# Self attention's tail in a hand-written order, two plain float32 expert pairs instead of four, and a sigmoid made of an exponential

### What is the reference?

```python
...
        scores = jnp.einsum('bqhd,bkhd->bhqk', q, k) / jnp.sqrt(jnp.float32(HD))
        causal = jnp.tril(jnp.ones((S, S), dtype=bool))
        scores = jnp.where(causal[None, None], scores, jnp.float32(-1000000000.0))
        attn = jax.nn.softmax(scores, axis=-1)
        o = jnp.einsum('bhqk,bkhd->bqhd', attn, v).reshape(B, S, NH * HD) @ Wo
        x = resid + o
        resid = x
        h = _rmsnorm(x, ln2_w)
        t = h.reshape(-1, H)
        T = t.shape[0]
        router_scores = jax.nn.sigmoid(t @ Wr)
        _, idx = jax.lax.top_k(router_scores + expert_bias[None, :], TOPK)
        w = jnp.take_along_axis(router_scores, idx, axis=1)
        w = w / jnp.sum(w, axis=-1, keepdims=True)
        wfull = jnp.zeros((T, E), jnp.float32).at[jnp.arange(T)[:, None], idx].set(w)
        g = jnp.einsum('th,ehi->tei', t, Wg)
        u = jnp.einsum('th,ehi->tei', t, Wu)
        act = jax.nn.silu(g) * u
        moe = jnp.einsum('tei,te,eih->th', act, wfull, Wd)
        shared = jax.nn.silu(t @ Wsg) * (t @ Wsu) @ Wsd
        return resid + (moe + shared).reshape(B, S, H)
...
```

### Which lines change?

Four things are done.

1. The regular slots of self attention end one pair earlier (15 slots instead of 22), and what is left of the last pairs is written out by hand on each engine, in an order of its own. The splits of the first expert pairs, which stood in slots 15, 17 and 19, come out of that stretch: two of ScalarE's stand behind its copy of the next to last and of the last quad's values, and their `lo` parts and that of the shared expert go to GpSimd behind its last normalisation. The last two quads of values go to two PSUM banks of their own.
2. `WHOLE` holds the expert pairs 2 and 4 instead of 3, 6, 9 and 12. The pairs 3 and 5 to 15 are split within the expert steps, from step 0 on, instead of eight pairs from step 2 on.
3. The router's sigmoid is computed as 1 / (1 + exp(-x)): ScalarE's exponential, then an addition and a reciprocal on VectorE. The sigmoid table is no longer loaded; the table of Silu is loaded right behind the exponential.
4. The weights of the chosen experts (`weights1`) are computed behind the first hidden rows instead of before them, and the plain float32 rows (`gained_whole`) behind the first Silu.

```diff
--- before.py
+++ after.py
@@ -60,7 +60,7 @@
 LOADS = 20
 LATE = [CHUNK[f"moe1_{_i}"] for _i in range(9, 15)]
 LATE_RING = 6 * FFN_CHUNK
-WHOLE = [CHUNK[k] for k in ("dense0", "dense1", "moe1_3", "moe1_6", "moe1_9", "moe1_12")]
+WHOLE = [CHUNK[k] for k in ("dense0", "dense1", "moe1_2", "moe1_4")]
 HI = [1 + sum(i not in WHOLE for i in range(j)) for j in range(len(SIZES))]
 def ring_places(chunks, size_of_ring):
     places, freed, at, owner = {}, {}, 0, {}
@@ -91,8 +91,8 @@
     kind, i = ROPE[u][0], int(ROPE[u][1:])
     return ("rope_lo" if kind == "k" else "q_tr"), i + 1
 LO_POOL = [CHUNK[k] for k in (
-    "xkv", "xq", "xo", "k", "v", "q0", "q1", "q2", "q3", "q4", "o0", "q6", "o2", "o4", "o6", "shared", "moe1_1", "moe1_5",
-    "moe1_10", "moe1_14")]
+    "xkv", "xq", "xo", "k", "v", "q0", "q1", "q2", "q3", "q4", "o0", "q6", "o2", "o4", "o6", "shared", "moe1_0",
+    "moe1_1", "moe1_5", "moe1_7", "moe1_9", "moe1_11", "moe1_13")]
 LO = []
 for _j in range(len(SIZES)):
     _sem = "whole" if _j in WHOLE else "lo_pool" if _j in LO_POOL else "lo_dve"
@@ -101,8 +101,8 @@
              13: "xq", 14: "xo"}
 X_SPLITS = {3: "k", 5: "v", 7: "q0", 9: "q1"}
 S_SPLITS = {1: "q4", 2: "q5", 3: "o0", 4: "q6", 5: "o1", 6: "q7", 7: "o2", 8: "o3", 9: "o4", 10: "o5", 11: "o6",
-            12: "o7", 13: "shared", 15: "moe1_0", 17: "moe1_1", 19: "moe1_2"}
-F1_SPLITS = {_i: f"moe1_{_i + 3}" for _i in range(2, E1 // 2 - 3)}
+            12: "o7", 13: "shared"}
+F1_SPLITS = {0: "moe1_3", **{_c - 4: f"moe1_{_c}" for _c in range(5, E1 // 2)}}
 IN_TURN = 3
 F0_CHUNKS = [f"dense{_i}" for _i in range(I0 // (2 * P))] + [f"moe0_{_i}" for _i in range(E0 // 2)]
 DENSE_CHUNKS = I0 // (2 * P)
@@ -266,7 +266,8 @@
         X_SLOTS = len(X_UNITS) + X_LAG_V
         LAG_T = 3
         K1_AT = 1
-        S_SLOTS = range(2 * (NQ - 1) + WO_AT + 1)
+        S_TAIL = PAIRS - 1
+        S_SLOTS = range(S_TAIL)
         X_QUERIES = {OWN: (5, 6), 1 - OWN: (7, 6)}
         X_VALUES, X_OUT = {OWN: 5, 1 - OWN: 6}, {OWN: 7, 1 - OWN: 4}
         X_SCORES = (0, 1, 4)
@@ -285,7 +286,7 @@
             p = slot - lag
             return [p] * (0 <= p < PAIRS - 1) + [PAIRS - 1] * (p == PAIRS - 2)
         def values_bank(q):
-            return 7 if q == NQ - 1 else 4
+            return {NQ - 2: 7, NQ - 1: 6}.get(q, 4)
         block = ctx.enter_context(nc.Block())
         @block.sync
         def _(sp):
@@ -382,21 +383,28 @@
             rope_add(ROPE.index("q0"))
             split_lo("q3")
             rope_add(ROPE.index("q1"))
+            def normal_pair(p):
+                pool.wait_ge(s["rc"], p + 1)
+                pool.tensor_tensor(prob[p % 4], prob[p % 4],
+                                   rec[:, p % 4, :].rearrange("p (e o) -> p e o", o=1).to_broadcast([P, 2, S]),
+                                   ALU.mult).then_inc(s["pn"], 1)
             for slot in S_SLOTS:
-                for p in pairs_at(slot, 2):
-                    pool.wait_ge(s["rc"], p + 1)
-                    pool.tensor_tensor(prob[p % 4], prob[p % 4],
-                                       rec[:, p % 4, :].rearrange("p (e o) -> p e o", o=1).to_broadcast([P, 2, S]),
-                                       ALU.mult).then_inc(s["pn"], 1)
+                if slot >= 2:
+                    normal_pair(slot - 2)
                 split_lo(S_SPLITS.get(slot - 2), (1,))
                 if slot == K1_AT + 4:
                     rope_add(ROPE.index("k1"))
                 q = quad_at(slot, Q_AT + 1)
                 if q is not None:
                     rope_add(ROPE.index(f"q{q}"))
-                split_lo(S_SPLITS.get(slot - 1), (0,))
+                if slot < S_TAIL - 1:
+                    split_lo(S_SPLITS.get(slot - 1), (0,))
+            for p in range(S_TAIL - 2, PAIRS):
+                normal_pair(p)
+            split_lo("shared")
+            split_lo("moe1_0")
             rstd(st[:, 3, OWN:T])
-            for c in range(3, E1 // 2):
+            for c in range(1, E1 // 2):
                 split_lo(f"moe1_{c}")
         @block.scalar
         def _(act):
@@ -588,38 +596,50 @@
                     act.wait_ge(s["pv"], p // 2 - 1)
                 copy(prob_t[p // 2 % 2][0][:, :, 2 * (p % 2):2 * (p % 2) + 2, :],
                      bank(2 + p % 2).rearrange("p (t e c) -> p t e c", t=T, e=2), s["phi"])
+            def o_hi(q):
+                act.wait_ge(s["pv"], q + 1)
+                if q >= 2:
+                    act.wait_ge(s["wo_mm"], q - 1)
+                copy(o_t[q % 2][0], bank(values_bank(q)).rearrange("p (h c) -> p h c", h=QUAD), s["ohi"])
             for slot in S_SLOTS:
                 if slot == 0:
                     exponentials(0)
-                elif 1 < slot <= PAIRS:
+                elif slot > 1:
                     exponentials(slot - 1)
                 q = {0: 1, 1: None}.get(slot, quad_at(slot, QT_AT + 1))
                 if q is not None:
                     q_hi(q)
                 q = quad_at(slot, PV_AT + 1)
                 if q is not None:
-                    act.wait_ge(s["pv"], q + 1)
-                    if q >= 2:
-                        act.wait_ge(s["wo_mm"], q - 1)
-                    copy(o_t[q % 2][0], bank(values_bank(q)).rearrange("p (h c) -> p h c", h=QUAD), s["ohi"])
-                for p in pairs_at(slot, LAG_T):
-                    phi(p)
+                    o_hi(q)
+                if slot >= LAG_T:
+                    phi(slot - LAG_T)
                 if slot == K1_AT + 5:
                     k_hi(1)
-                if slot == S_SLOTS.stop - 2:
-                    act.activation(table_dump[:, 2:3], ident[:, 0:1], ACT.Sigmoid).then_inc(s["warmed"], 1)
                 split_hi(S_SPLITS.get(slot))
-            act.wait_ge(s["warmed"], 4)
+            exponentials(PAIRS - 2)
+            phi(PAIRS - 4)
+            exponentials(PAIRS - 1)
+            phi(PAIRS - 3)
+            o_hi(NQ - 3)
+            phi(PAIRS - 2)
+            phi(PAIRS - 1)
+            o_hi(NQ - 2)
+            split_hi("moe1_0")
+            o_hi(NQ - 1)
+            split_hi("moe1_1")
             act.wait_ge(s["res_ready"], 1)
             square(n[:, OWN, :], 3, OWN)
             act.wait_ge(s["tr_norm"], 6)
             gained_hi(xt_b, bank(4), GAIN_LN2, slice(0, P))
-            split_hi("moe1_4")
             act.wait_ge(s["logits"], 2)
-            act.activation(bank(6, E1, 2 * E1), bank(6, 0, E1), ACT.Sigmoid).then_inc(s["route_a"], 1)
-            act.wait_ge(s["xt_lo"], XT_MOE1)
-            gained_whole(bank(4), GAIN_LN2, P)
-            ffn("f1", ACT.Silu, F1_SPLITS)
+            act.activation(bank(6, E1, 2 * E1), bank(6, 0, E1), ACT.Exp, scale=-1.0).then_inc(s["route_a"], 1)
+            act.activation(table_dump[:, 2:3], ident[:, 0:1], ACT.Silu).then_inc(s["warmed"], 1)
+            def whole_rows(i):
+                if i == 0:
+                    act.wait_ge(s["xt_lo"], XT_MOE1)
+                    gained_whole(bank(4), GAIN_LN2, P)
+            ffn("f1", ACT.Silu, F1_SPLITS, whole_rows)
         @block.tensor
         def _(pe):
             def product3(o, lhs, rhs, start=True, stop=True, passes=SPLIT3, skip=True):
@@ -905,7 +925,7 @@
                 last.then_inc(s["sc"], 1)
             def weighted_values(q):
                 pe.wait_ge(s["plo"], 2 * q + 2)
-                if 0 < q < NQ - 1:
+                if 0 < q < NQ - 2:
                     pe.wait_ge(s["olo"], q)
                 g = q * QUAD * G // NH
                 for t in range(T):
@@ -929,20 +949,27 @@
                 if q is not None:
                     form(q)
             for slot in S_SLOTS:
-                if slot < PAIRS:
-                    scores(slot)
-                for p in pairs_at(slot, LAG_T):
-                    probabilities_t(p)
+                scores(slot)
+                if slot >= LAG_T:
+                    probabilities_t(slot - LAG_T)
                 stage(Q_AT, queries, slot)
                 stage(QT_AT, query_transposes, slot)
                 if slot == K1_AT:
                     keys(1)
-                if slot < 2 * (NQ - 1) + PV_AT:
-                    stage(WO_AT, quad_out, slot)
-                    stage(PV_AT, weighted_values, slot)
-                else:
-                    stage(PV_AT, weighted_values, slot)
-                    stage(WO_AT, quad_out, slot)
+                stage(WO_AT, quad_out, slot)
+                stage(PV_AT, weighted_values, slot)
+            scores(PAIRS - 1)
+            probabilities_t(PAIRS - 4)
+            quad_out(NQ - 4)
+            probabilities_t(PAIRS - 3)
+            weighted_values(NQ - 3)
+            probabilities_t(PAIRS - 2)
+            probabilities_t(PAIRS - 1)
+            weighted_values(NQ - 2)
+            quad_out(NQ - 3)
+            weighted_values(NQ - 1)
+            quad_out(NQ - 2)
+            quad_out(NQ - 1)
             keep_busy(BUSY_MIXTURE, 3)
             pe.wait_ge(s["normed"], 3 * T + 1)
```

(75 more changed lines are left out.)

### Where does the old version spend its time?

One profiled execution on the slowest core, in us unless ns is written; L12 is line 12 of the kernel. 1 busy time (PEld: TensorE's weight loads), 2 busy tenths in 40 slices (PEclk: granted clock), 3 DMA queues, 4 the chain that ended last, 5 costly groups with the idle time before them and its releaser, 6 DMA issues.

```text
span 264.3 us, 3889 instructions; the slowest of 8 cores (256.6 to 264.3 us)
## 1 busy us (share of the span) xinstructions
PE 230.1 (87%) x1276; PEld 190.9 (72%) x1276; DVE 173.8 (66%) x404; ACT 148.6 (56%) x364; POOL 113.3 (43%) x92
## 2 busy tenths in 40 slices
PE   1568998899689899999699999799996877999995
PEld 0333786798488699998487977799995656777784
DVE  2732769756736776756587899796786426585562
ACT  2416775246433676782416689486895735666821
POOL 5110032701440476782361699866684500505410
PEclk9999888888755888888888888888997999999999
DMA  4999834200770502000200392252403069960000
GB/s 105 300 352 343 293 87 162 79 0 2 238 236 14 229 1 76 7 0 0 79 2 0 125 312 104 64 177 63 175 2 119 1 223 270 337 244 1 2 0 20
DMA packets 8995, 32.03 MB, mean 121 GB/s; under 512 B 2320, under 2 KB 2832, under 8 KB 8976
## 3 DMA queue, kind: packets, MB, share of 16 engines
q1 hardware_dynamic: 8976, 31.79, 36.2%
HBM read 31.66 MB, written 0.13 MB: 120 GB/s over the span
## 4 chain that ended last, share of the span: by engine, by line
PE 55%; DVE 19%; POOL 10%; issue 7%; ACT 7%; DMA 1%; SPq 0%; DVEq 0%; ACTq 0%; POOLq 0%
PE banks L627 31%; PE banks L684 4%; DVE w_raw_r L1000 4%; PE banks L632 3%; POOL work L388 3%; PE banks L631 3%; ACT w_hi L415 2%; PE banks L890 2%; PE banks L701 2%; POOL work L380 2%; POOL w_raw_r L338 2%; PE banks L709 2%; PE banks L807 2%; PE banks L635 2%; POOL work L363 2%
## 5 line engine op out<-in xcount | busy, mean ns | idle before, releaser
L338 POOL TENSOR_TENSOR w_raw_r<-w_raw,w_hi 128x512 fp32r<-128x512 f32 (+4 forms) x30 | 46.0, 1536 | 23.8 <-ACT w_hi L415 23.8
L404 ACT ACTIVATE work_r<-banks 128x512 fp32r<-128x512 f32 x51 | 30.3, 601 | 30.3 <-PE banks L890 12.6
L415 ACT ACTIVATE w_hi<-w_raw 128x768 fp32r<-128x768 f32 (+4 forms) x49 | 45.9, 941 | 0.0
L1000 DVE TENSOR_TENSOR w_raw_r<-w_raw,w_hi 128x768 fp32r<-128x768 f32 (+2 forms) x27 | 32.6, 1220 | 2.3 <-ACT w_hi L415 2.1
L469 ACT ACTIVATE silu_out<-banks 128x256 f32<-128x256 f32 (+1 forms) x33 | 12.5, 381 | 33.5 <-PE banks L627 21.7
L627 PE MATMUL banks<-work_r 128*128 128x256 f32 (+1 forms) x144 | 30.4, 352 | 0.2 <-DVE work_r L1305 0.2
L331 POOL TENSOR_TENSOR st<-st,neg_half 128x1 f32<-128x1 f32 (+1 forms) x14 | 7.9, 567 | 52.2 <-DVE st L965 52.2
L627 PEld LDWEIGHTS banks<-work_r 128*128 128x128 f32 x144 | 24.7, 210 | 2.5 <-issue 0.6
L1099 DVE SCALAR_TENSOR_TENSOR hidden<-silu_out,wexp,banks 128x128 f32<-128x128 f32 x48 | 14.5, 344 | 16.9 <-ACT silu_out L469 16.7
L631 PE MATMUL banks<-work_r 128*128 128x128 f32 (+1 forms) x80 | 25.5, 344 | 0.0
L632 PE MATMUL banks<-work_r 128*128 128x128 f32 (+1 forms) x80 | 22.5, 306 | 0.0
(11 more groups left out here) (210 smaller groups left out, 635.4 us busy)
## 6 DMA issues: line engine op xcount, KB each, us to landing
w_raw<-in_weights SPq DMA_DIRECT2D x18, 768.0 KB, 8.1
w_raw<-in_weights SPq DMA_DIRECT2D x20, 512.0 KB, 5.6
work<-in_weights SPq DMA_DIRECT2D x6, 768.0 KB, 13.6
w_raw<-in_weights SPq DMA_DIRECT2D x2, 384.0 KB, 14.3
tables<-in_tables SPq DMA_DIRECT2D x1, 576.0 KB, 12.8
on_all<-in_on_all SPq DMA_DIRECT2D x1, 404.0 KB, 9.1
x<-in_x SPq DMA_DIRECT2D x1, 256.0 KB, 4.1
work<-in_ctx SPq DMA_DIRECT2D x1, 128.0 KB, 2.2
```

The costliest lines, as they stand in the source:

```text
L338: ins = pool.tensor_tensor(part(j, 1)[:, c], raw_chunk(j)[:, c], f32(part(j, 0))[:, c], ALU.subtract)
L404: act.activation(dst, src, ACT.Copy, scale=scale).then_inc(done, 1)
L415: ins = act.activation(part(j, 0)[:, c], raw_chunk(j)[:, c], ACT.Copy)
L1000: ins = dve.tensor_tensor(part(j, 1)[:, c], raw_chunk(j)[:, c], f32(part(j, 0))[:, c], ALU.subtract)
```

### What were the times without the change?

| | |
|---|---|
| time, median of 3 runs | 266.67 us (266.47 to 266.77) |
| the profiled execution, span of its slowest core | 264.3 us (cores from 256.6 to 264.3 us) |
| TensorE busy over the span | 230.1 us, 87% |
| VectorE, ScalarE, GpSimd busy | 173.8, 148.6, 113.3 us |
| last scores of self attention to its last output product | about 194.5 to 213.6 us of the span |
| row norm, router, first hidden rows of the shared expert | about 213.6 to 222.4 us |
| 222.4 to 258.2 us (the expert steps) | TensorE 35.8 us busy of 35.8 us, ScalarE 21.1, VectorE 22.0, GpSimd 10.9 |
| granted TensorE clock, 201.8 to 207.3 us | 0.71 of full speed; 0.99 to 1.00 in the stretches beside it |

### Faster or slower?

Slower: a run takes 3.3% more time than it did.

The changed kernel takes 275.27 us (median of 4 runs), the kernel before beside it 266.57 us: a ratio of 1.0331, with a 95% interval from 1.0298 to 1.0363. The forecast was 261.6 us, faster. The ratios here leave out executions in which the cores of one die were slowed down, the medians do not. The profiled execution's span is 273.5 us on its slowest core, against 264.3 us before.

The account below looks back on a forecast made before the run. No engine was taken as full at attention's end, where TensorE waits; the router had waits around VectorE and ScalarE work; TensorE bound the expert steps. 4.8 - 0.7 + 1.0 = 5.1 us less gave 261.6 us, range 259.9 to 263.8 us.

Parts of the forecast that it names:

- The end of attention: End of self attention: taking out weight splits and filling gaps recovers 4.8 us of 5.5 us in TensorE waits and clock.
- ScalarE and the two engines of the `lo` parts have room for two more splits: Expert steps: ScalarE, VectorE and GpSimd can take two more weight splits; no time was added for this.
- The slower side that was named: Expert steps: twelve splits in a row and late loads cost 0.5 to 1 us a step, about 268 us; slower: chance 0.04.
- The router: Router stretch: first hidden rows about 1.3 us earlier, then TensorE waits about 2 us; 0.7 us worse in sum.
- Two fewer plain pairs: Expert steps, bound by TensorE: plain pair 2.58 us, split pair 2.10 us, so two fewer plain pairs save 1.0 us.

### Why was the prediction wrong?

The main cause of the slowdown from 266.6 to 275.3 us is that weight splits on GpSimd now run at the same time as VectorE instructions that cannot proceed beside them. VectorE then stands still until GpSimd's instruction of about 3.4 us is done, TensorE waits for VectorE, and its clock falls to half behind the wait. With the product of the normalised rows in a form that GpSimd does not hold up, and with GpSimd only writing zeros instead of subtracting in the expert steps, the changed kernel took 259.9 us where the kernel before took 265.9 us. So these collisions cost 14.7 us (1.0331 - 0.9777 = 5.54% of 265.9 us), and without them the change is faster.

- **The end of attention: right, somewhat too small.** The forecast took out waits of 2.35 and 1.56 us and a stretch at a clock of 0.71 and counted 4.8 us. Attention's last product ended 5.9 us earlier, at 207.7 instead of 213.65 us, with TensorE busy for 5.89 of the last 5.96 us at full clock.
- **The row norm: missing from the sum.** The forecast kept this stretch as it was. But the new order puts GpSimd's split of expert pair 1 right behind the reciprocal root, the very moment at which VectorE multiplies the rows by it. The product took 3.50 us instead of 0.35, TensorE idled for 3.76 us, and its clock was 0.50 for the next 7.7 us. With the product also writing its row sums, GpSimd's split as long and as early as it was, the product took 0.48 us, the stretch from attention's last product to the first transpose of hidden rows 7.53 instead of 13.08 us, and the kernel 270.6 us: 1.4% less.
- **"ScalarE and the two engines of the `lo` parts have room for two more splits": this step failed.** (The `lo` parts of the weights are made by VectorE and GpSimd.) The forecast gave the step no cost. VectorE and GpSimd don't have their room independently of each other. From the first expert step on, the change gives GpSimd five splits instead of three and VectorE seven instead of five, nearly by turns, so that each of the first twelve steps has one for one of them, and a GpSimd split of 3.4 us is longer than a step. Three VectorE splits of 0.95 us grew to about 4 us, and an update of 0.48 us to 2.73. All waits of TensorE over 0.2 us in these steps ended on VectorE. With GpSimd's reads gone the kernel took 263.9 us, 4.1% less, though ScalarE and VectorE had just as much to split.
- **The slower side that was named had the wrong cause.** It spoke of 268 us through ScalarE and late loads. Twelve splits in a row on ScalarE and the same loads gave 259.9 us once the collisions were gone. ScalarE was full in the step behind the first hidden rows (busy for 2.58 of 2.58 us), where the forecast had counted a wait; in later steps it was busy for about 2.1 of 2.3 us and did not hold TensorE up. The chance of 0.04 for slower covered neither collision.
- **The router: right.** The forecast had the first hidden rows 1.3 us earlier; from attention's last product to them it is 7.53 us without the collisions and 8.91 us before, 1.4 us less. It had TensorE wait about 2 us before the second hidden rows and the first down product. Without the collisions these waits are 0.84 + 0.63 = 1.5 us, and the first two steps behind the first hidden rows take 5.83 us instead of 3.53. About 0.3 us of this is pair 2's plain gate and up (1.72 instead of 1.40 us), the other 2.0 us are these waits and 0.5 us around them.
- **Two fewer plain pairs: 1.0 us forecast, most of it there, but covered up.** Without collisions the steps from the first hidden rows to the last take 38.23 us, before 36.90. The first two are 2.3 us longer, as said; all the others together take 32.40 us instead of 33.37, 1.0 us less. Of the 1.3 us that fewer plain products should save in them (three gate and up products at 0.32 us and two down products at 0.16 us, worked out from the times of plain and split ones) 0.3 us are missing, and no run says why. With the four plain pairs of before and nothing left out the kernel took 263.1 us.

By parts: -5.9 + 4.2 + 10.8 = 9.1 us for the change, and, with the same 5.9 us, -5.9 - 1.4 + 1.3 = -6.0 us for it without collisions, as the times say (259.9 against 265.9 us).

The trace before did hold the sign. It had three VectorE splits of the same 1536 columns, of 1.76, 1.95 and 2.31 us, and the forecast used the first and the last as prices. Both longer ones began while a GpSimd split was running: at 198.22 us beside one of 1.02 us that had begun at 197.90 us, and at 209.29 us beside the second of two that ran from 205.98 to 209.63 us. Different durations for one instruction of one shape ask for a reason.

What stays open: how the twelve splits should lie on the two engines so that nothing is left out and nothing collides; no such order was tried.

### What carries over to other kernels?

Free time of VectorE and GpSimd can't be added up: before work goes to GpSimd, list the VectorE instructions beside it that read two operands from SBUF, and plain products of a tensor and a scalar, and see which of them TensorE waits for. Put GpSimd's long instructions where VectorE reads one operand from PSUM (0.42 us beside a GpSimd split as without one), or give the one critical VectorE instruction a form that is not held up, as the product with row sums was (0.48 us instead of 3.50). In a trace, look for the same instruction and shape with two durations; that is where a hidden lock shows.

### What did the runs show of the hardware?

- A short collision has a long price through the clock: 3.76 us without TensorE work at the row norm were followed by 7.7 us at the 1.2 GHz level, in which 512-column matmuls took 0.63 us instead of 0.40. With a wait of 0.75 us in the same place the clock stayed at 1.00. In the expert steps waits of 3.86 and 1.99 us were each followed by a stretch at 0.50; from 222.80 to 252.98 us the clock was 0.89, an estimated 3.3 us (0.11 x 30.18) on top of 6.5 us of waits.
- The form with an accumulator costs VectorE 0.48 + 0.08 us against 0.35 us for the plain product of 256 columns; for 0.1 to 0.2 us more it is not held up by a GpSimd split that began 0.07 us earlier.
- It goes both ways: GpSimd's split of 1536 columns took 4.28 us instead of 3.43 where a VectorE split had started 0.01 us earlier (222.95 and 222.96 us).
- A VectorE split of 768 columns takes 0.95 us beside a GpSimd memset of 1536 columns, as it does alone; the memset takes 1.38 or 1.39 us whether it or the split began first.
